# The causal mask of the diagonal tiles moved from TensorE matmuls to VectorE's maximum

### Which function is being tuned?

```python
xn = _layernorm(x, axis=-1)
# attention on xn: q, k, v = xn @ Wq, Wk, Wv, rotary embedding on q and k
scores = jnp.einsum('bhqd,bhkd->bhqk', q, k_h) / math.sqrt(HEAD_DIM)
scores = jnp.where(causal[None, None], jnp.finfo(scores.dtype).min, scores)
attn = jax.nn.softmax(scores, axis=-1)
ctx = jnp.einsum('bhqk,bhkd->bhqd', attn, v_h)
s = ctx.transpose(0, 2, 1, 3).reshape(b, t, D_OUT) @ Wo
g = _silu(jnp.einsum('bsd,od->bso', xn, ternary_quantize_groupwise(weight)))
x = x + s * g
```

### Which lines change?

On a diagonal tile `score_for_max` issues no mask matmuls any more. VectorE takes the maximum of such a tile with one `tensor_tensor_reduce` for each head instead of one `tensor_reduce` for two or four heads. It adds the part of a mask tile `causal` (bf16, 512 columns, zero but for the triangle in the last 128) that is as wide as the tile's keys, writes the sum back over the scores, and accumulates the negated maximum (as a minimum of the scaled sum) into the same place as before. Other tiles are as before. GpSimd makes one mask tile instead of two pairs of tiles, and the first waits for these constants change. The planner's costs change with it (less for a diagonal tile's scores on TensorE, more for its maximum on VectorE), and so its orders can change on all engines.

```diff
-            add("PE", "max", (n, s, p, h), (max(0.19, w * 0.00045) + 0.13 * diagonal(s, h)) * both,
+            add("PE", "max", (n, s, p, h), max(0.19, w * 0.00045) * both,
                 [("SP", "load", n), ("ACT", "k_out", last_tile)], "unit", [taken])
-            add("DVE", "max", (n, s, p, h), w * both * 0.00209 + 0.15,
+            taking = 2 * both * (w * 0.00104 + 0.11) if diagonal(s, h) else w * both * 0.00209 + 0.15
+            add("DVE", "max", (n, s, p, h), taking,
...
-        one_of_two = sb("one_of_two", [P, 2, P], BF16)
-        above = sb("above", [P, 2, P], BF16)
+        causal = sb("causal", [P, W], BF16)
...
+            pool.affine_select(out=causal[:, W - P:W], in_=causal[:, W - P:W], compare_op=ALU.is_ge, fill=LOWEST, base=0,
+                               pattern=[[-1, P]], channel_multiplier=1).then_inc(made, 1)
...
             def maximum(n, s, p, h):
+                if (n, s, p, h) == MAXES[0]:
+                    dve.wait_ge(made, 5)
...
-                dve.tensor_reduce(to, pair_view(b, p, keys(s, h)), AX.X, ALU.max, negate=True).then_inc(max_taken, 1)
+                w = keys(s, h)
+                if not diagonal(s, h):
+                    dve.tensor_reduce(to, pair_view(b, p, w), AX.X, ALU.max, negate=True).then_inc(max_taken, 1)
+                    return
+                for i in range(len(pairs_in(p))):
+                    for r in range(2):
+                        scores = bank[:, b + r, i * w:(i + 1) * w]
+                        last = dve.tensor_tensor_reduce(scores, scores, causal[:, W - w:W], -1.0, -LOWEST, ALU.add, ALU.min,
+                                                        accum_out=to[:, i, r:r + 1])
+                last.then_inc(max_taken, 1)
...
-                                         kst[rows, g, h * W:h * W + w], start=True, stop=not diag)
-                    for a in range(2 * diag):
-                        for r in range(2):
-                            rows = row_half(r, ROW)
-                            last = pe.matmul(bank[:, b + r, (i + 1) * w - P:(i + 1) * w], one_of_two[rows, a, :],
-                                             above[rows, a, :], start=False, stop=(a == 1))
+                                         kst[rows, g, h * W:h * W + w], start=True, stop=True)
...
-            pe.wait_ge(made, 12)
+            pe.wait_ge(made, 2)
```

More of the change, by code:

```diff
@@ L549, in _ @@
             pool.memset(ident[:, :], 0.0).then_inc(zeroed, 1)
-            pool.memset(one_of_two[:, :, :], 0.0).then_inc(zeroed, 1)
-            pool.memset(above[:, :, :], 0.0).then_inc(zeroed, 1)
-            pool.wait_ge(zeroed, 3)
+            pool.memset(causal[:, :], 0.0).then_inc(zeroed, 1)
+            pool.wait_ge(zeroed, 2)
             pool.affine_select(out=ident[:, :], in_=ident[:, :], compare_op=ALU.not_equal, fill=1.0, base=0,
@@ L878, in k_turn @@
             def k_turn(t):
+                if t == 0:
+                    pe.wait_ge(made, 3)
                 pe.wait_ge(k_low, t + 1)
@@ L891, in score_for_max @@
                 unit_free("max", n, s, p, h)
-                diag = diagonal(s, h)
                 for i, q in enumerate(pairs_in(p)):
@@ L926, in value @@
                 r, w = ROUND[n, kt], queries(b, kt)
+                if r == 0:
+                    pe.wait_ge(made, 4)
                 if kt == 0:
```

### Where does the old version spend its time?

The page is one execution under the profiler, slowest core; times in us unless marked ns, Lnnn a source line. Parts: engine busy times, 40 slices in busy tenths (PEclk is TensorE's granted clock), DMA queues, the critical chain, the costliest instruction groups (busy, mean ns, idle before and its releaser), DMA issues.

```text
span 388.1 us, 7062 instructions
## 1 busy us (share of the span) xinstructions
PE 354.8 (91%) x2560; PEld 167.8 (43%) x2560; DVE 248.0 (64%) x340; ACT 203.6 (52%) x282; POOL 79.6 (21%) x135
## 2 busy tenths in 40 slices
PE   1999798897998999999999999999988988999984
PEld 0557464554444445443444443334343433434331
DVE  1697897874136565767787776667686767651015
ACT  2454522325665345563465657666657446765841
POOL 4023331202221122122201303031210301114130
PEclk9999999998799999999999999999999969999999
DMA  8500462003112220222110222212030000000002
GB/s 263 210 27 3 125 104 46 5 5 112 19 33 37 44 41 15 38 43 41 25 23 3 36 61 59 42 58 42 29 73 0 6 0 5 2 1 3 2 0 110
DMA packets 11920, 17.36 MB, mean 45 GB/s; under 512 B 2352, under 2 KB 4144, under 8 KB 11888
## 3 DMA queue, kind: packets, MB, share of 16 engines
q1 hardware_dynamic: 10544, 16.26, 17.9%
q10 hardware_dynamic: 1344, 0.66, 0.6%
HBM read 8.26 MB, written 2.36 MB: 27 GB/s over the span
## 4 chain that ended last, share of the span: by engine, by line
PE 82%; DVE 5%; ACT 4%; DMA 3%; issue 3%; SPq 2%; POOL 0%; ACTq 0%; DVEq 0%
PE bank L934 18%; PE bank L896 13%; PE bank L920 13%; PE bank L865 11%; PE bank L951 8%; PE bank L978 7%; PE bank L902 4%; DVE m_neg L767 3%; PE bank L884 2%; PE bank L942 2%; SPq L515 2%; DMA w_qkv<-L_attn_Wv 2%; ACT probs L670 2%; DMA qst<-q_high 1%; PE bank L966 1%
## 5 line engine op out<-in xcount | busy, mean ns | idle before, releaser
L767 DVE TENSOR_REDUCE m_neg<-bank 128x2 f32<-128x1024 f32 (+3 forms) x160 | 176.0, 1117 | 72.6 <-PE bank L902 44.6
L670 ACT ACTIVATE probs<-bank 128x1024 f32<-128x1024 f32 (+2 forms) x160 | 147.5, 939 | 90.2 <-PE bank L920 89.5
L896 PE MATMUL bank<-kst,qst 48*128 48x512 f32 (+3 forms) x384 | 78.1, 415 | 4.6 <-ACT probs L670 1.9
L934 PE MATMUL bank<-probs,v_all 128*32 128x512 f32 (+3 forms) x768 | 80.4, 501 | 0.2
L920 PE MATMUL bank<-qst,kst 50*128 50x512 f32 (+3 forms) x384 | 70.6, 406 | 6.2 <-DVE m_neg L767 4.5
L896 PEld LDWEIGHTS bank<-kst,qst 48*128 48x128 f32 x384 | 37.3, 187 | 63.3 <-issue 58.6
L599 POOL TENSOR_SCALAR_AFFINE_SELECT probs<-probs 128x512 f32<-128x512 f32 x64 | 40.5, 634 | 117.8 <-ACT probs L670 117.6
L920 PEld LDWEIGHTS bank<-qst,kst 50*128 50x128 f32 x384 | 34.5, 188 | 48.3 <-issue 47.3
L865 PE MATMUL bank<-w_qkv,xnT 128*128 128x256 f32 (+1 forms) x128 | 50.4, 520 | 3.2 <-DMA w_qkv<-L_attn_Wv 2.0
L902 PE MATMUL bank<-above,one_of_two 64*128 64x128 bf16 x512 | 36.8, 224 | 0.0
L951 PE MATMUL bank<-w_linT,xnT 128*128 128x512 f32 x64 | 36.7, 660 | 0.0
(11 more groups left out here) (65 smaller groups left out, 220.5 us busy)
## 6 DMA issues: line engine op xcount, KB each, us to landing
x_ring<-L_attn_x SPq DMA_DIRECT2D x16, 256.0 KB, 3.1
qst<-q_high SPq DMA_DIRECT2D x64, 64.0 KB, 2.3
qst<-q_low SPq DMA_DIRECT2D x32, 64.0 KB, 2.3
out<-x_ring SPq DMA_DIRECT2D x8, 256.0 KB, 2.1
w_qkv<-L_attn_Wq SPq DMA_DIRECT2D x1, 1024.0 KB, 7.2
probs<-L_ffn_weight SPq DMA_DIRECT2D x1, 1024.0 KB, 10.6
w_qkv<-L_attn_Wo SPq DMA_DIRECT2D x1, 1024.0 KB, 5.4
qst<-m_home SPq DMA_DIRECT2D x32, 8.0 KB
```

The costliest lines, as they stand in the source:

```text
L670: act.activation(to, pair_view(b, p, w), ACT.Exp, scale=SM_SCALE).then_inc(exp_done, 1)
L767: dve.tensor_reduce(to, pair_view(b, p, keys(s, h)), AX.X, ALU.max, negate=True).then_inc(max_taken, 1)
L896: last = pe.matmul(bank[:, b + r, i * w:(i + 1) * w], qst[rows, buf, q, s % SPAN * P:(s % SPAN + 1) * P], kst[rows, g, h * W:h * W + w], s ...
L934: last = pe.matmul(bank[j * 2 * HD:(j + 1) * 2 * HD, ACC_BANK, W - w:W], v_all[:, g, kt, :], probs[:, r % PROBS, j, W - w:W], start=(kt == ...
```

### How fast was the old version?

| | |
|---|---|
| time, three runs | 392.95 us median (390.15 to 394.98) |
| the profiled execution | 389.82 us; span 388.1 us |
| TensorE (PE), matmuls | busy 354.8 us, 91% of the span |
| VectorE (DVE) | 248.0 us, 64% |
| ScalarE (ACT) | 203.6 us, 52% |
| GpSimd (POOL) | 79.6 us, 21% |
| chain of waits that ended last | PE 82%, DVE 5%, ACT 4%, DMA 3%, issue 3% |
| all maxima (L767), 160 instructions | 176.0 us, 1117 ns each |
| mask matmuls (L902), 512 | 36.8 us of PE busy time |
| 100 to 160 us: PE, DVE busy | 58.86 us, 30.51 us of 60 |
| 160 to 280 us: PE, DVE busy | 119.47 us, 88.71 us of 120 |
| granted TensorE clock, mean | 0.982 |

### Did it help?

Faster: a run takes 3.4% less time than it did.

The changed kernel takes 379.12 us (median of 4 runs, 377.4 to 379.86) against 392.04 us before in the same comparison: a ratio of 0.966, 95% interval 0.958 to 0.973, so about 13 us faster. The profiled execution took 378.47 us, its span is 376.4 us.

A forecast was written before the change was run, and what follows sets the result against it. The prediction took TensorE to bound the kernel where the change acts. Its sum was 393 - 13 (mask matmuls gone) + 5 (TensorE waiting for longer maxima) = 385 us, with a range of 373 to 401 us.

The forecast's parts named there:

- TensorE's share: On TensorE, 512 mask matmuls in 128 groups of four go, about 0.10 us of issue each: 13 us of TensorE time removed.
- VectorE's share: On VectorE, diagonal tiles' maxima take 7.8 us a block instead of 6: about 30 us more busy time over 16 blocks.
- the old reductions: On VectorE, the reductions replaced for the four diagonal tiles of a block were put at 6 us.
- The give-back: Longer maxima hold the three shared bank pairs longer and TensorE waits: about 5 us lost.
- The place of the give-back: The about 5 us were to be lost from 280 to 345 us and in the turns before 100 us.

### Why was the prediction right?

The forecast of 385 us, 8 us less than before, had the direction right; the measured gain was about 13 us, inside the range. The main cause is the one it named. With mask and maximum as before, but in the changed kernel's orders, the kernel took 388.08 us; with the mask matmuls left out in the same orders it took 375.77. So the 512 small matmuls cost 12.3 us, the largest single term of the change. The gain isn't theirs alone: the longer maxima take some 4 us back, and the planner's new orders, which the forecast's sum leaves out, add 5.6 to 8.9 us, depending on the mask they are tried with. The forecast misses by 6 us, about what that missing term is worth: the range held it, the reasoning did not.

- *TensorE's share: 128 groups of four mask matmuls, 0.10 us each by the starts of their neighbours, 13 us.* Right: 12.3 us in the new orders, 10.2 us in the old ones. Most of it is also won where the forecast said, behind 100 us, where TensorE is saturated: in the new orders the first matmul of the gate's linear layer starts at 93.9 us with the mask matmuls and at 91.2 without, the first of the output projection at 195.9 and 186.9, the last at 380.7 and 368.3, so the lead grows from 2.7 to 9.0 and 12.4 us. The busy time of the group, 36.8 us, would have misled by a factor of three, since these matmuls overlap the scores on either side.
- *VectorE's share: 30 us more busy time, from the durations of other two-operand instructions.* Mis-sized: 20.7 us. The single passes were judged well (717 ns measured at 512 columns, 690 guessed from rows that read one operand from PSUM and one from SBUF, as the masked maximum does), but they were added end to end, while each starts before the one ahead of it is listed as ended: 0.25 us from start to start at 128 columns, where the pass is listed with 324 ns. That is some 6 us of the difference (16 x 7.8 = 125 us forecast, 118.6 measured); the rest is the old reductions (98.4 us, forecast 16 x 6 = 96) and rounding. The accumulator's read of 142 ns, which the forecast left open, starts together with the next head's pass.
- *The give-back: 5 us.* About right. The changed kernel's ratio of 0.966 lies 1.0% above the 0.956 of the same orders with no mask at all, about 4 us (2.4 us between the two profiled executions); in the old orders the same step is 1.4%, 5.6 us. VectorE has slack for most of its 20 us. That longer maxima make TensorE wait for bank pairs is seen too: its waits for a maximum before a first score are 1.9 us, and 0.4 us with no mask.
- *What the sum had no term for: the planner's new orders.* The mask as before, run in the new orders, already gains 5.6 us (ratio 0.986). Walked one way, the ratio goes from 1 to 0.986 (new orders), to 0.956 (matmuls gone) and back to 0.966 (longer maxima): of 394 us, -5.6 - 11.9 + 4.0 = -13.5 us (from the unrounded ratios). Walked the other way, it goes from 1 to 0.974 (matmuls gone), back to 0.988 (longer maxima) and to 0.966 (new orders): -10.2 + 5.6 - 8.9 = -13.5 us. So the mask's move by itself is worth 4.6 us in the old orders and some 8 in the new ones, and the orders 5.6 us with the old mask and 8.9 with the new: about as much as the move. The orders don't spare waits: with the old mask TensorE's idle time is 33.3 us in the old orders and 34.6 in the new ones, while its busy time with the same matmuls falls from 354.8 to 351.8 us at mean clocks of 0.982 and 0.996. With no mask in either, busy time falls from 345.0 to 336.1 us at 0.954 and 0.991. In the old orders the clock falls to half after some clusters of waits; 17 useless matmuls put into six such waits of the kernel before held it at 1.00 from 88 to 104 us and made the kernel faster, ratio 0.988 (0.977 to 0.998). In the two profiled executions with the old mask the larger part of the difference between the orders is the fall near 310 us, which nobody filled.
- *The place of the give-back: longer maxima that make TensorE wait from 280 to 345 us and in the turns before 100 us.* Half wrong. From 280 to 345 us TensorE is busy for 57.57 us of 65 after the change and 57.12 before, and its clock is up from 0.95 to 1.00. Its new idle time lies from 220 to 280 us (busy for 54.87 us of 60 after, 60.00 before), and it isn't the maxima's: in the same orders with no mask at all TensorE is busy for 54.38 us there. Before 100 us the give-back is real: of the 2.4 us by which the changed kernel trails the one with no mask in the profiled executions, 2.1 are there when the gate's linear layer begins (93.3 us, 91.2 with no mask). Most of it isn't waiting in those two: six matmuls at 73 us take 4.25 us instead of 2.74, at a clock of 0.57 where the other has 1.00. (From 280 to 345 us the kernel with no mask has a fall of its own, 0.97, which can hide a cost of the maxima there.)

The Trainium skill, page "TensorE: Matmul & The Clock Gate", section "What's actually happening", says that TensorE's clock has a full and a half level and that how busy the engine has recently been decides between them. The trace agrees: in the kernel before there are windows at 0.50 and at 1.00, a fall within 8 us in which TensorE was busy for 2.77 and then 3.22 us of 4, and none where useless matmuls had filled those waits to 4.00 and 4.00. It doesn't show what decides: from 72 to 80 us TensorE was busy for 2.79 and 3.36 us of 4, and the clock stayed at 1.00.

The same skill, page "VectorE: DVE Perf Modes", section "Two Vector instructions with no wait between them", says that an instruction which also writes out its accumulator is two, the main one and the read. The trace agrees: 256 masked maxima show 256 passes and 256 reads of 142 ns.

What stays open: with the new mask in the old orders the useless matmuls didn't hold the clock, ratio 0.999, so it isn't shown that the clock alone makes up the whole difference between the orders. For the kernel before, which of the two falls (near 97 us and near 312 us) costs how much was tried for the first only. The mean clock differs between executions of one kernel (0.947 to 0.982 before), and each trace shows one execution, so where the clock falls is known for one execution of each kernel. The price of the masked maximum in the new orders rests on two comparisons whose intervals overlap.

### What carries over to other kernels?

Price a small matmul by the starts of its neighbours, not by its busy time: on TensorE that gave 13 us where 12.3 were measured. Price a chain of instructions on VectorE likewise: 256 passes listed with 521 ns each, 133 us end to end, took 118.6. Where a planner fixes the orders from costs, a change of costs is a change of orders: run the old work in the new orders, and the new work in the old ones, before crediting the gain to the work; the two need not give the same (here 5.6 and 8.9 us for the orders). When two orders of the same matmuls differ in TensorE's busy time rather than its idle time, look at the granted clock, and at what the engine waited for before it fell.

### What did the runs show of the hardware that was not expected?

Work that nobody needs can pay: 17 matmuls of 256 columns, laid into waits of 0.45 to 1.2 us, took the kernel before from 392.74 to 389.17 us in the median (ratio 0.988, 0.977 to 0.998), though one of four executions took 393.4 us, and with the new mask they brought nothing clear. In the two executions that were profiled, longer instructions on VectorE cost TensorE more by its clock than by waiting: with the masked maxima six matmuls at 73 us took 4.25 us at 0.57, with no mask 2.74 at 1.00; that the maxima bring this fall in every execution isn't shown. And executions of one kernel, in one order, differ by what the clock does: the new mask in the old orders, with such matmuls added, took 384.9 us at a mean clock of 0.973 and 390.1 to 390.3 us at 0.954 to 0.956.
